# A two-layer sequence kernel: x and the norm's output transposed by DMA, FFN weights cast to bf16 in DRAM first

### What is the reference?

```
# gated slot attention, H=4 heads, K=V=256, M=64 slots, scanned over T=2048 tokens
q = swish(x @ Wq); k = swish(x @ Wk); v = x @ Wv
f = log_sigmoid(x @ Wf) / 8;  s = 1 - exp(f)
hk = hk * exp(f) + k (x) s;   p = softmax((q * K**-0.5) . hk)
hv = hv * exp(f) + s (x) v;   o = p . hv
x1 = layernorm(x + (rmsnorm_per_head(o) * g_norm_w) @ Wo)
hidden = x1 @ W1 + b1                                   # W1 is 1024 x 4096
act = relu(hidden + (cos(th)*wr + sin(th)*wi) * wi * sin(th + 0.1*hidden) * 0.1)
y = layernorm(x1 + act @ W2 + b2)                       # W2 is 4096 x 1024
```

### What does the change do?

x is still loaded as bf16 by GpSimd's queue, but SP issues one DMA per unit that transposes it from SBUF into `xfm`. x1 in bf16 is stored as rows to DRAM (`x1b`, 2 KB a row), and each chunk of the feed-forward part is loaded by one transposing DMA from there; the first two of them are issued when SP comes to the last four units. 16 TensorE transposes and 2 VectorE evictions a unit go. GpSimd's queue casts W1 and W2 from DRAM to DRAM into bf16 in 32 pieces of 1 MB of f32 each, two at each of the units 1 to 16; W1 is then loaded as bf16 where it was loaded before, and W2, all four quarters, when attention is over. Some steps are changed besides: at the start the four gates come before the exponentials, in banks and buffers of their own, q, k and v weights are loaded in halves, and four banks are used for the first projections; the rows for the phases come after them. Matmuls of 64 rows are ordered so that neighbours use different halves of the array and different banks; the second half of the norm's statistics moves into the next unit.

```
-    x1fm_h = nc.dram_tensor("x1fm", [D, NT], BF16, kind="Internal")
+    x1b_h = nc.dram_tensor("x1b", [NT, D], BF16, kind="Internal")
+    w1b_h = nc.dram_tensor("w1b", [D, DFF], BF16, kind="Internal")
+    w2b_h = nc.dram_tensor("w2b", [DFF, D], BF16, kind="Internal")
...
+            def x_transpose(m):
+
+                g = m // 4
+                if g >= 2:
+                    ge(e, s_z, 4 * (g - 1))
+                    ge(e, s_v, 8 * (g - 1))
+                    ge(e, s_qk, 16 * (g - 1))
+                ge(e, s_xfm[m % 4], 16 * g)
+                src = vb("xb0", m * 1024, 1024) if m < 8 else vb("xb", m % 2 * 1024, 1024)
+                e.dma_start_transpose(
+                    out=vb("xfm%d" % (g % 2), 0, 4096).rearrange("p (dc t) -> p dc t", dc=8)[
+                        :, :, m % 4 * 128:(m % 4 + 1) * 128], in_=src).then_inc(s_xfm[m % 4], 16)
+
+            for i in range(2):
+                e.wait_ge(s_xbp[i], 16)
+                for m in range(4):
+                    x_transpose(4 * i + m)
...
+                if n == NU - 4:
+
+                    e.wait_ge(s_z, NU)
+                    e.wait_ge(s_v, 2 * NU)
+                    for c in range(2):
+                        for i in range(2):
+                            ge(e, s_sb[i], 16 * 2 * (c + 1))
+                        e.dma_start_transpose(out=XF(c, 0, 4096).rearrange("p (dc t) -> p dc t", dc=8),
+                                              in_=x1b_h.ap()[c * CF:(c + 1) * CF, :]).then_inc(s_xf[c], 16)
...
-                m = n - 3
-                if 0 <= m < NU:
-                    e.wait_ge(s_x1f, m + 1)
-                    e.dma_start(out=x1fm_h.ap().rearrange("(dc p) n -> p dc n", p=128)[:, :, m * 128:(m + 1) * 128],
-                                in_=x1f(m).rearrange("p (dc t) -> p dc t", dc=8)).then_inc(s_sf[m % 2], 16)
+                if n + 8 < NU:
+                    e.wait_ge(s_xb[n % 2], 16 * (n // 2 + 1))
+                    x_transpose(n + 8)
...
+                    e.wait_ge(s_x1b, m + 1)
+                    e.dma_start(out=x1b_h.ap()[m * 128:(m + 1) * 128, :], in_=x1b(m, 0, 1024)).then_inc(s_sb[m % 2], 16)
             for n in range(4):
                 e.wait_ge(s_st[n], 16 * (NU // 4))
                 if n == 0:
                     ge(e, s_x1b, NU)
                 e.dma_start(out=XS(n), in_=x1tm_h.ap()[n * 128:(n + 1) * 128, :]).then_inc(s_xt[n], 16)
+            for i in range(2):
+                e.wait_ge(s_sb[i], 16 * (NU // 2))
...
-                    e.dma_start(out=XF(c % 2, 0, 4096).rearrange("p (dc t) -> p dc t", dc=8),
-                                in_=x1fm_h.ap().rearrange("(dc p) n -> p dc n", p=128)[
-                                    :, :, (c + 2) * CF:(c + 3) * CF]).then_inc(s_xf[c % 2], 16)
+                    e.dma_start_transpose(out=XF(c % 2, 0, 4096).rearrange("p (dc t) -> p dc t", dc=8),
+                                          in_=x1b_h.ap()[(c + 2) * CF:(c + 3) * CF, :]).then_inc(s_xf[c % 2], 16)
...
+            def to_bf16(out_h, in_h, i, s):
+
+                r = in_h.shape[0] // 16
+                e.dma_start(out=out_h.ap()[i * r:(i + 1) * r, :].rearrange("r (a f) -> (r a) f", f=1024),
+                            in_=in_h.ap()[i * r:(i + 1) * r, :].rearrange("r (a f) -> (r a) f", f=1024)).then_inc(s, 16)
...
-                    for g in range(4):
-                        e.dma_start(out=W1v(g * 8192, 8192).rearrange("p (dc f) -> p dc f", dc=2),
-                                    in_=w1_h.ap()[g * 256:(g + 1) * 256, :].rearrange(
-                                        "(dc p) f -> p dc f", p=128)).then_inc(s_w1[g], 16)
-                    e.wait_ge(s_z, NU)
-                    e.dma_start(out=W2C(0, 8192).rearrange("p (fc d) -> p fc d", fc=8),
-                                in_=w2_h.ap()[0:1024, :].rearrange("(fc p) d -> p fc d", p=128)).then_inc(s_w2[0], 16)
+                    e.wait_ge(s_pre1, 16 * 16)
+                    for dc in range(8):
+                        e.dma_start(out=W1v(dc * 4096, 4096), in_=w1b_h.ap()[dc * 128:(dc + 1) * 128, :],
+                                    max_dma_last_dim=1024).then_inc(s_w1[dc // 2], 16)
+                if 1 <= n <= 16:
+                    if n <= 8:
+                        to_bf16(w1b_h, w1_h, 2 * n - 2, s_pre1)
+                        to_bf16(w1b_h, w1_h, 2 * n - 1, s_pre1)
+                    else:
+                        to_bf16(w2b_h, w2_h, 2 * n - 18, s_pre2)
+                        to_bf16(w2b_h, w2_h, 2 * n - 17, s_pre2)
...
-                    ge(e, s_x1T, m - 1)
+                    if m >= 2:
+                        e.wait_ge(s_sb[m % 2], 16 * (m // 2))
                     e.tensor_copy(x1b(m, 0, 1024), XS(m % 4)).then_inc(s_x1b, 1)
-            for gi in range(1, 4):
-                if gi == 1:
-                    e.wait_ge(s_a, 2 * NU)
+            e.wait_ge(s_a, 2 * NU)
+            e.wait_ge(s_pre2, 16 * 16)
+            for gi in range(4):
                 e.dma_start(out=W2C(gi * 8192, 8192).rearrange("p (fc d) -> p fc d", fc=8),
-                            in_=w2_h.ap()[gi * 1024:(gi + 1) * 1024, :].rearrange(
+                            in_=w2b_h.ap()[gi * 1024:(gi + 1) * 1024, :].rearrange(
...
-                ge(t, s_silu, i - 1)
-                qk(0, i, PS[i % 2][:, 0:512])
-            t.wait_ge(s_wv, 16)
-            for m in range(4):
-                for hf in range(2):
-                    ge(t, s_silu, 15 + hf)
-                    ge(t, s_vev, 2 * m + hf - 1)
-                    v_half(m, hf, PS[hf][:, 0:512])
-            t.wait_ge(s_xbp[1], 16)
-            for m in range(4, 8):
-                ge(t, s_xfm, m - 1)
-                x_transposes(m, PB[4 + m % 2])
-            t.wait_ge(s_sel, 1)
-            ge(t, s_xfm, 8)
+                if i % 4 == 0:
+                    t.wait_ge((s_wq if i < 8 else s_wk)[i // 4 % 2], 16)
+                ge(t, s_silu, i - 3)
+                qk(0, i, QB[i % 4])
+                if i < 4:
+                    t.wait_ge(s_G, i + 1)
+                    cumsum(ZB[i], vf("xt", i * 256, 256))
+            for hf in range(2):
+                t.wait_ge(s_wv[hf], 16)
+                for m in range(4):
+                    ge(t, s_silu, 13 + 2 * hf + m if 4 * hf + m < 2 else 16)
+                    ge(t, s_vev, 4 * hf + m - 1)
...
-                    for g in range(2):
+                    for p in range(2):
+                        for g in range(2):
+                            i_ = t.matmul(PS[2 + g][:, p * 256:(p + 1) * 256], wtm(m, (2 * g + p) * 128, 128),
+                                          v_u(m, (2 * p + g) * 256, 256), start=p == 0, stop=p == 1 and m % UPS == 0)
+                    if m % UPS:
                         for p in range(2):
-                            h = 2 * p + g
-                            out = PS[2 + g][:, p * 256:(p + 1) * 256]
-                            i_ = t.matmul(out, wtm(m, (2 * g + p) * 128, 128), v_u(m, h * 256, 256), start=p == 0,
-                                          stop=p == 1 and m % UPS == 0)
-                            if m % UPS:
-                                i_ = t.matmul(out, pt2t(m, p * 128, 128, 64 * g, 64 * g + 64),
+                            for g in range(2):
+                                i_ = t.matmul(PS[2 + g][:, p * 256:(p + 1) * 256], pt2t(m, p * 128, 128, 64 * g, 64 * g + 64),
                                               hvb(m, p * 256, 256, 64 * g, 64 * g + 64), start=False, stop=p == 1)
-                        if g == 1:
-                            i_.then_inc(s_o, 1)
+                    i_.then_inc(s_o, 1)
...
-                    ge(t, s_x1b, m + 1)
-                    ge(t, s_x1f, m)
-                    ge(t, s_ktm, st(min(n + 1, NU)))
-                    ge(t, s_ot, min(n - 1, NU))
-                    for dc in range(8):
-                        i_ = transpose(PB[5][:, dc * 128:(dc + 1) * 128], x1b(m, dc * 128, 128), IDB, dc == 0, dc == 7)
-                    i_.then_inc(s_x1T, 1)
...
-                if n + 8 < NU:
-                    t.wait_ge(s_xb[n % 2], 16 * (n // 2 + 1))
-                    ge(t, s_ot, n)
-                    x_transposes(n + 8, PB[5])
...
-            def x_evict(m, bank):
-                v.wait_ge(s_xT, m + 1)
-                v.tensor_copy(vb("xfm%d" % (m // 4 % 2), 0, 4096).rearrange("p (dc t) -> p dc t", dc=8)[
-                    :, :, m % 4 * 128:(m % 4 + 1) * 128],
-                    bank[:, :].rearrange("p (dc t) -> p dc t", dc=8)).then_inc(s_xfm, 1)
...
+                m2 = n - 2
+                if 0 <= m2 < NU:
+                    v.wait_ge(s_x1p, 2 * m2 + 2)
+                    v.bn_stats(col(C_ST + 6, 6), XS(m2 % 4)[:, 512:1024]).then_inc(s_bn, 1)
+                    v.wait_ge(s_bn, 2 * m2 + 2)
+                    ge(v, s_x1, m2 - 1)
+                    v.bn_aggr(col(C_MV + 2 * (m2 % 2), 2), col(C_ST, 12)).then_inc(s_mv, 1)
+                    v.wait_ge(s_mv, m2 + 1)
```

(125 more changed lines are left out.)

44 lines of the change are left out of this document (10 added, 34 removed).

### What did one profiled run look like?

How to read it: one execution, slowest core, us unless ns; L and a number is a source line. 1 busy time by engine, 2 the same in 40 slices (tenths; PEclk the granted TensorE clock), 3 DMA queues, 4 the chain that set the end, 5 groups by cost and what they waited for, 6 DMA issues and landing times.

```text
span 1807.6 us, 28034 instructions; the slowest of 8 cores (1793.3 to 1807.6 us)
## 1 busy us (share of the span) xinstructions
PE 1616.2 (89%) x9143; PEld 791.5 (44%) x9143; DVE 811.4 (45%) x1676; ACT 684.2 (38%) x1336; POOL 131.7 (7%) x165
## 2 busy tenths in 40 slices
PE   3989999999899999845099999999999999999998
PEld 2445454455454545422044444444444444444443
DVE  1045455555554555644043452543526344263442
ACT  2335555555555555422032331423315232241421
POOL 1011111111111111201000000000000000000000
PEclk8989999999999999977599999999999999999999
DMA  9622222222222211494921111011110110101101
GB/s 144 122 81 65 63 71 71 71 71 69 69 70 59 66 47 60 105 169 129 172 83 47 47 47 70 24 47 59 36 70 24 59 58 24 70 24 47 47 1 47
DMA packets 76589, 122.42 MB, mean 68 GB/s; under 512 B 36896, under 2 KB 46624, under 8 KB 75424
## 3 DMA queue, kind: packets, MB, share of 16 engines
q1 hardware_dynamic: 62384, 88.39, 14.9%
q0 software_dynamic: 14064, 32.25, 11.6%
HBM read 110.92 MB, written 41.94 MB: 85 GB/s over the span
## 4 chain that ended last, share of the span: by engine, by line
PE 76%; DVE 8%; DMA 6%; issue 5%; ACT 4%; DVEq 0%; SPq 0%; ACTq 0%; POOL 0%; POOLq 0%
PE ps L567 24%; PE ps L557 23%; PE ps L335 11%; PE ps L354 6%; DMA x1fm<-M 4%; PE ps L346 2%; ACT L895 2%; PE ps L323 2%; DVE M L688 1%; DMA M<-x1fm 1%; PE ps L442 1%; PE ps L439 1%; DVE M L712 1%; DVE M L702 1%; DVE M L585 1%
## 5 line engine op out<-in xcount | busy, mean ns | idle before, releaser
L557 PE MATMUL ps<-M 128*128 128x512 bf16 x2048 | 446.2, 380 | 49.6 <-DMA M<-x1fm 45.9
L567 PE MATMUL ps<-M 128*128 128x512 bf16 x2048 | 443.3, 379 | 0.0
L557 PEld LDWEIGHTS ps<-M 128*128 128x128 bf16 x2048 | 200.2, 98 | 294.2 <-issue 55.5
L796 DVE SCALAR_TENSOR_TENSOR M<-M,ps 128x512 bf16<-128x512 bf16 x256 | 190.5, 747 | 297.8 <-ACT M L943 291.1
L567 PEld LDWEIGHTS ps<-M 128*128 128x128 bf16 x2048 | 200.4, 98 | 241.6
L335 PE MATMUL ps<-M 128*128 128x512 bf16 x1024 | 247.5, 388 | 13.2 <-DVE M L585 12.8
L943 ACT ACTIVATE M<-ps,M 128x512 bf16<-128x512 f32 x256 | 174.3, 687 | 220.4 <-DVE M L796 175.9
L323 PE MATMUL ps<-M 128*128 128x128 bf16 (+1 forms) x1139 | 94.4, 228 | 91.7 <-DVE M L702 57.4
L765 DVE TENSOR_TENSOR M<-ps,M 128x512 f32<-128x512 f32 x64 | 41.2, 686 | 242.6 <-PE ps L567 241.5
L335 PEld LDWEIGHTS ps<-M 128*128 128x128 bf16 x1024 | 97.5, 101 | 116.7 <-issue 22.4
L354 PE MATMUL ps<-M 128*128 128x512 bf16 x512 | 131.8, 405 | 7.6 <-DVE M L717 4.2
(11 more groups left out here) (112 smaller groups left out, 1404.0 us busy)
## 6 DMA issues: line engine op xcount, KB each, us to landing
M<-x SPq DMA_DIRECT2D x32, 512.0 KB, 3.8
x1tm<-M SPq DMA_DIRECT2D x32, 512.0 KB, 3.5
M<-w POOLq DMA_DIRECT2D x8, 2048.0 KB, 38.6
M<-x1tm SPq DMA_DIRECT2D x32, 512.0 KB, 3.3
y<-M SPq DMA_DIRECT2D x32, 512.0 KB, 2.6
x1fm<-M SPq DMA_DIRECT2D x32, 256.0 KB, 2.7
M<-x1fm SPq DMA_DIRECT2D x8, 1024.0 KB, 5.5
M<-x POOLq DMA_DIRECT2D x24, 256.0 KB, 4.0
```

The source lines that it names most:

```text
L557: i_ = t.matmul(HB[g % 4], W1v(dc * 4096 + fc * 128, 128), XF(c % 2, dc * CF, CF), start=dc == 0, stop=dc == 7)
L567: i_ = t.matmul(YB[n % 2][dh], ACTB(fc * CF + tt * 128, 128), W2C(fc * 1024 + dh * 512, 512), start=fc == 0, stop=fc == 31)
L796: v.scalar_tensor_tensor(TB(g % 2), SINB(g % 2), COEF(fc), HB[g % 4], ALU.mult, ALU.add).then_inc(s_hs, 1)
```

### How fast was the old version?

| | before |
|---|---|
| time, median of 3 runs | 1806.24 us (1804.99 to 1809.26) |
| profiled execution: its own time | 1809.15 us |
| its span on the slowest core | 1807.6 us |
| spans of the 8 cores | 1793.3 to 1807.6 us |
| TensorE busy | 1616.2 us (89%) |
| VectorE, ScalarE, GpSimd busy | 811.4 (45%), 684.2 (38%), 131.7 (7%) |

### What was predicted before the run?

TensorE was taken to bound the units and the feed-forward part, DMA the stretch between. Gains of 60 + 74 + 8 = 142 us (units, that stretch, start; feed-forward unchanged) gave 1664 us, range 1610 to 1770.

### What happened to the run time?

Run time went down by 7.2%.

The new kernel takes 1676.04 us (median) against 1807.75 us for the kernel before on the same chip: ratio 0.9276, 95% interval 0.9255 to 0.9297.

A forecast was written before the change was run, and what follows sets the result against it.

The forecast's parts named there:

- the units with projections ahead: 663 us of units, set by TensorE: 48 us gained in a stretch of 520 us, 60 us over all of them.
- the stretch between them and the feed-forward part: Behind the units, set by DMA: removing small-piece stores and a late chunk load saves 94 us but for some 20.
- the start: Before the first unit: with the gates no longer between exponentials, a gain of about 8 us.
- three DMAs: Behind the units: two x1fm stores in small pieces beside weight loads, 49.3 and 20.3 us, and the first chunk's load, 24.4 us.
- gross sum: Units, 180 to 700 us: copy waits, transposes and 64-row matmuls together give at most 73 us in 520.
- the waits for the copies of transposed x and x1: Units, 180 to 700 us: TensorE's waits for VectorE's copies go, 16.1 us for x1 and 12.8 + 5.7 us for x.
- the time of the transposes: Units, 180 to 700 us: some 16 of every 34 TensorE transposes go, about 27 of 61.1 us.
- the matmuls of 64 rows overlapping in pairs: Units, 180 to 700 us: if 64-row matmuls overlap in pairs, half of their 23.5 us goes, 12 us.
- the cut by a third: Units: two thirds of at most 73 us taken, 48 us, since other waits between engines, bank 5's users above all, replace them.
- The way to the other side: Units: transposing DMAs slower than a unit (some 22 us) make SP's queue set the pace, about 1955 us; chance of slower 0.15.
- milder form: Last units: the two chunk loads hold up their traffic by some tens of us; called likelier, so the range leans upward.

### Why was the prediction nearly right in its sum, and wrong in four of its steps?

The prediction was 1664 us, in a range of 1610 to 1770; 1676.04 us was measured. Its sum was 60 us from the units with projections ahead, 74 us from the stretch between them and the feed-forward part, and 8 us from the start. That the total came so near is in part luck: a loss at the start stood against a larger gain in the units, from other sources; and within the stretch a term counted too long stood against one counted too short.

**The main cause.** Two stretches give 73 and 74 us of the 133 us by which the spans differ (with 15 us lost at the start). The main cause is not the transposing by itself. In the stretch from the 29th unit to the feed-forward part, the most comes from loading the first two chunks of x1 before the last units are through: with these loads alone moved back behind the last store, TensorE waited 46.2 us for them again, the stretch grew from 80.5 to 126.4 us, and the span from 1674.2 to 1724.3 us. In the 28 units, the most comes from two steps of another kind than the transposes: the kernel before with only the new order of 64-row matmuls and the moved statistics had its 28 units shortened from 664.9 to 618.4 us, 46.5 of the 72.7 us. Taking the transposes off TensorE is left with 26.2 us of the units' gain.

**The stretch behind the 28 units: 74 us predicted, 74.1 measured.** The mechanism was named (stores in small pieces and a late load of the first chunk, beside the weights' loads). The agreement of the numbers is in part luck, because the sum took the lengths of three DMAs (49.3, 20.3 and 24.4 us) as if TensorE stood still through all of them. Beside the store of 49.3 us it worked on, and waited 18.5 us at the longest; units 28 to 30 together fell from 68.1 to 48.8 us, 19 us. The other 55 us came from the last unit and what follows it: the wait of 45.9 us for the first chunk, and 9 us more, in which a wait of 5.6 us for GpSimd's cast of the last x1, ahead of its transpose, is the largest piece. The parts, as measured one at a time: bf16 weights alone in the kernel before took the stretch from 154.6 to 130.7 us, 24 us; the early chunk loads, 46 us in the new kernel. Rows of 2 KB make the last store short, 2.4 us where 20.3 us stood, but a transposing load of a chunk issued beside W2's load took 37.2 us, and from W2's issue to the chunk's landing 39.9 us passed where it had been 47.0. Without the early issue the stretch was 126.4 us, 4 us less than with bf16 weights alone, so all else in it, the shorter store and W2's later first quarter among it, bought little.

**The units: 60 us predicted, 72.7 measured, from other sources.** The prediction ascribed 62 of the 74 us of its gross sum (in a stretch of 520 us) to the waits for the copies of transposed x and x1 (34.6 us) and to the time of the transposes (27 us), and 12 us to the matmuls of 64 rows overlapping in pairs.
- The order of these matmuls was mis-sized. Undone in the new kernel, it costs 0.84 us a unit and 21.5 us over the 28 units (1703.1 against 1676.0 us in all), where 12 us in 520 was the gross term, about 15 us over the units, before the cut by a third. And the overlap is the smaller part of it. Of eight matmuls that alternated between 128 and 64 rows each took 0.21 us, 1.70 us together; with each kind together they take 0.86 us. There the full ones start 0.11 us apart and two of 64 rows start together, a pair every 0.12 us, which saves some 0.2 us; the other 0.6 us is that TensorE changes between 128 and 64 rows twice and not eight times, at some 0.1 us each (estimates from the starts in the trace). The Trainium skill, in "TensorEngine Tiling (Array Packing)", section "Theoretical Speedup", gives up to 2x for a contraction of 64 or fewer rows. The trace agrees: a pair of 64-row matmuls takes 0.12 us where one full one takes 0.11.
- The wait for the copy of x was for the most part not one for the transposes. VectorE's copy stood behind the second half of the norm's statistics at the end of a unit, and the next unit's projection waited for it. In the run that moved the statistics and changed the order, with all transposes in place, this wait fell from 18.5 us in 520 to 3.9 us in 460. Moving the statistics is worth 25.0 us of the 46.5 by subtraction of the order's 21.5; no run moved them alone, but the units without a copy of x gained only what the order gives, 0.85 us, and those with one 1.73 us. It was in the profile. In the kernel before, at the end of a unit whose successor begins a group of projections, VectorE went through sum (L744), statistics, aggregate and scaling before the copy of x (L585), and the matmul that had waited 2.1 us for this copy began at 379.5 us:

```profile
376.62 0.69 DVE L744 TENSOR_TENSOR M<-ps,M 128x512 f32<-128x512 f32 x1 [0.27 <-PE ps L354]
377.41 0.69 DVE L746 BATCH_NORM_STATS2 M<-M 128x6 f32<-128x512 f32 x1
378.28 0.21 DVE L749 BATCH_NORM_AGGREGATE M<-M 128x2 f32<-128x12 f32 x1 [0.17 <-DVE M L746]
378.59 0.15 DVE L751 TENSOR_SCALAR M<-M 128x1 f32<-128x1 f32 x1
378.70 0.69 DVE L585 COPY M<-ps 128x1024 bf16<-128x1024 bf16 x1
```

  A row of waits that names the copy says who ends the wait, not what kept the copy late.
- What was left of the transposes is small. With x on TensorE again in the new kernel, the units take 603.8 instead of 592.2 us: 11.6 us for 24 units' 8 transposes and one copy, 0.5 us each. The rest of the 26.2 us, 14.6, falls to x1 by subtraction; it was not tried alone, but units 25 to 27, where only x1 is still transposed, took 21.59 us with x1 on TensorE and take 21.00 us without, 0.6 us a unit. The prediction's cut by a third for new waits was fair: the wait for VectorE's state update has grown from 3.3 us in 520 to 16.7 us in 460, where 34.6 us in 520 of waits for copies went.

**The start: 8 us of gain predicted, 15.1 us of loss measured.** This step failed. The prediction counted what the gates no longer wait for (the exponentials) and did not ask what the gates now wait for: TensorE's transposes needed no DMA engine, while the new ones run where the loads of the weights of q, k and v keep the 16 engines full (DMA share 1.0 and above from 10 to 80 us). The first four 256 KB transposes took SP up to 9.2 us each to issue and 15.4 to 20.0 us to land. With these loads held back until the four had landed, the same transposes were issued in 1.3 us each and landed in 3 to 4 us, and the first unit began at 86.0 us instead of 103.5: contention, not a cost of the transpose. Even so the gain over the 88.4 us of the kernel before is 2.4 us, not 8. In the Trainium skill, "DMA: Bandwidth & Descriptors", section "Issuing engines are not separate DMA queues" says that DMAs from all issuers run on the same 16 engines and interleave, and that the issue is usually short beside the transfer. The first half agrees with this start; the second does not hold for transposes beside full queues, by the 9.2 us of one issue.

**The way to the other side** (SP's queue sets the pace because transposes are slow) did not come in the new kernel. In the units the transposes landed in 12.6 us (median; some 14 us beside the casts), below the 21 us of a unit, and the units with casts and transposes were as long as those without. With the weights' loads held back at the start, one core of eight did show it once: a transpose landed 24.5 us after its issue, and TensorE waited 12.0 us. Its milder form was there, two chunk transposes holding SP for 39.9 us in the last units, but it cost little: with them moved away, these units kept 16.3 to 16.7 us where they had 16.2 to 16.3.

**Left open.** Why a store in 256 B pieces took 49.3 us beside W1's load in f32 and at most 23.8 us beside loads in bf16, by bytes or by the size of pieces: 8 KB instead of 4 KB pieces for W1 in the new kernel changed the issue of the transposes from 39.9 to 38.5 us, which speaks against the pieces for these sizes only. Three rivals were not tried: the first chunks of x1 stored with features first and loaded early by plain DMAs, which might give the same 46 us without any transposing DMA; the statistics moved alone; and the steps of the start one at a time.

### What carries over to other kernels?

When a change is a bundle, price each step by a run of its own, on both sides (alone in the old kernel, undone in the new one): here the transposes by DMA, after which the change is named, brought 26 us in the units and lost more than half of that again at the start, while an order of matmuls and three moved instructions of VectorE brought 46. Before blaming an operation for a wait, read what its engine did just ahead of it; a few instructions moved behind it can remove the wait without touching it. Work moved to DMA cost nothing in the units, where the queues had been a quarter full, and was dear at the start, where they were full. Issue loads that the next stage needs so early that their slowness is hidden (the first chunk took 37.8 us to land beside W1's load, and nobody waited for it), and hold bulk loads back until the small transfer that heads the chain has landed.

### What did the runs show of the hardware that was not expected?

- The issue of a transposing DMA is not a fixed cost of the issuing engine: 1.3 us for 256 KB with the weights' loads held back, up to 9.2 us beside them or beside the casts, 39.9 us for two of 1 MB beside W1's load (4.0 to 4.9 us each in the feed-forward part). Everything behind it on that engine waits as long.
- With the weights' loads held back, 256 KB from SBUF to SBUF landed in 3.1 to 3.9 us. In the feed-forward part 1 MB from DRAM landed in 6.0 to 7.6 us, 137 to 174 GB/s, where the plain load of a chunk took 5.2 to 6.0 us in the kernel before; issued 2.7 us behind W2's load in bf16 it took 37.2 us. The Trainium skill's "DMA: Bandwidth & Descriptors", section "Latency and other measured facts", has 261 GB/s for transposes with a non-contiguous middle dimension; the measured figure is lower, and it counts all the time from issue to landing.
- Matmuls of 128 and of 64 rows (256 columns) that alternate took 0.21 us each. Each kind together, full ones came every 0.11 us and pairs of 64 rows every 0.12 us, with some 0.1 us lost at each change between the kinds.
